# FFN 1: half of a group's products between the halves of the older group's rounding

## The edit

On VectorE the products of a group are now two calls of two sequences each. The first call of group i stands between `rounded(i-1, 0)` and `rounded(i-1, 1)`, where all four products used to stand at the head of the next iteration. On ScalarE the third and fourth gate function of group i stand between `clip(i-1, 0)` and `clip(i-1, 1)`. For the first group the first products come ahead of `stats4(2)`. No instruction is added or removed, and TensorE's and GpSimd's programs stay as they are.

```diff
@@ ScalarE, ffn1
                 input_magnitudes(1)
+                silu(0, 2)
+                silu(0, 3)
                 for i in range(1, B // GROUP + 2):
 
-                    if i <= B // GROUP:
-                        silu(i - 1, 2)
-                        silu(i - 1, 3)
                     if i >= 2:
@@
                     if i <= B // GROUP:
                         clip(i - 1, 0)
+                    if i < B // GROUP:
+                        silu(i, 2)
+                        silu(i, 3)
+                    if i <= B // GROUP:
                         clip(i - 1, 1)
@@ VectorE, ffn1
-                def products(g):
-                    if g:
+                def products(g, pair):
+                    if g and pair == 0:
                         dve.wait_ge(f["p1"], hidden_count(g - 1, GROUP - 1, 4))
-                    for j in range(GROUP):
+                    for j in (2 * pair, 2 * pair + 1):
@@
                 input_scales(1)
+                products(0, 0)
                 stats4(2)
                 for i in range(1, B // GROUP + 2):
                     if i <= B // GROUP:
-                        products(i - 1)
+                        products(i - 1, 1)
@@
                     if i <= B // GROUP:
                         rounded(i - 1, 0)
+                    if i < B // GROUP:
+                        products(i, 0)
+                    if i <= B // GROUP:
                         rounded(i - 1, 1)
```

## The program it belongs to

```python
def fake_quant_nvfp4(x, global_scale):
    xb = x.reshape(sh[:-1] + (sh[-1] // BLOCK, BLOCK))
    amax = jnp.max(jnp.abs(xb), axis=-1, keepdims=True)
    sc = jnp.clip(amax / FP4_MAX * global_scale, 0.0, FP8_MAX)
    sc8 = sc.astype(jnp.float8_e4m3fn).astype(jnp.float32)
    dq = sc8 / global_scale
    safe_dq = jnp.where(dq == 0.0, 1.0, dq)
    a = jnp.clip(jnp.abs(xb) / safe_dq, 0.0, FP4_MAX)
    q = jnp.sign(xb) * _FP4_VALS[jnp.digitize(a, _FP4_MIDS)]
    return (q * dq).reshape(sh)
...
gate_out = nvfp4_linear(x, gate_w, s_in[0])
up_out = nvfp4_linear(x, up_w, s_in[0])
hidden = jax.nn.silu(gate_out) * up_out
return nvfp4_linear(hidden, down_w, s_in_down[0])
...
x = x + _L1_ffn_ref(_layernorm(x, axis=-1), ...)
```

## Baseline

| | |
|---|---|
| time before, median of 3 runs | 798.98 us (791.98 to 799.16) |
| profiled execution, its own time | 796.89 us |
| its span | 795.1 us |
| granted TensorE clock, mean | 0.792 |
| VectorE busy | 479.2 us (60%) |
| ScalarE busy | 433.5 us (55%) |
| GpSimd busy | 301.9 us (38%) |
| TensorE matmuls busy | 542.9 us (68%) |
| products (line 1968), 16 | 741 to 752 ns each, first start 381.2, last 462.1 us |
| gate functions (line 1100), 16 | 667 to 687 ns each, first start 379.0, last 461.3 us |

### Its profile

The page is one execution under the profiler, slowest core; times in us unless marked ns, Lnnn a source line. Parts: engine busy times, 40 slices in busy tenths (PEclk is TensorE's granted clock), DMA queues, the critical chain, the costliest instruction groups (busy, mean ns, idle before and its releaser), DMA issues.

```text
span 795.1 us, 18435 instructions
## 1 busy us (share of the span) xinstructions
PE 542.9 (68%) x5619; PEld 361.5 (45%) x5619; DVE 479.2 (60%) x1400; ACT 433.5 (55%) x1045; POOL 301.9 (38%) x551
## 2 busy tenths in 40 slices
PE   5899999869997788883332224999994148872442
PEld 4577777655565555552010112556552135651231
DVE  2678777606443477674877763566766743326763
ACT  2767777644432366565576646455552024445774
POOL 2344544434654134322344356343412034324410
PEclk9999999968997589895555555798998558896556
DMA  8733333300001243430000001333320024550001
GB/s 226 217 76 76 71 67 79 75 1 1 0 11 30 62 99 91 107 82 10 1 0 0 0 1 49 89 95 78 89 71 11 0 70 126 143 129 0 0 2 53
DMA packets 102631, 47.54 MB, mean 60 GB/s; under 512 B 82160, under 2 KB 92080, under 8 KB 102448
## 3 DMA queue, kind: packets, MB, share of 16 engines
q1 hardware_dynamic: 102576, 46.87, 23.7%
HBM read 26.92 MB, written 19.92 MB: 59 GB/s over the span
## 4 chain that ended last, share of the span: by engine, by line
PE 30%; issue 26%; DVE 13%; POOL 9%; ACT 7%; DMA 5%; DVEq 4%; POOLq 3%; SPq 2%; ACTq 1%
PE bank L524 3%; PE bank L458 3%; PE bank L827 3%; DMA scratch_q<-q_parts 2%; DMA stacks<-scratch_q 2%; PE bank L473 2%; PE bank L565 2%; PE bank L800 2%; PE bank L802 2%; POOL tmp_a L1372 2%; DVE mx L1788 2%; PE bank L604 2%; PE bank L490 1%; DVE small L1598 1%; DVE xn L1764 1%
## 5 line engine op out<-in xcount | busy, mean ns | idle before, releaser
L963 ACT ACTIVATE probs<-bank 128x512 f32<-128x512 f32 x160 | 90.9, 595 | 51.8 <-PE bank L494 47.1
L1788 DVE TENSOR_REDUCE mx<-bank 128x4 f32<-128x512 f32 x160 | 103.9, 684 | 20.2 <-PE bank L473 19.5
L1405 POOL CAST q_parts<-resid 128x128 bf16<-128x128 f32 x48 | 14.3, 298 | 96.5 <-DVE resid L1804 96.3
L524 PE MATMUL bank<-probs,v_slot 128*9 128x128 f32 x1024 | 46.6, 304 | 2.6 <-ACT probs L963 0.6
L560 PE MATMUL bank<-w_ident,xn 128*128 128x128 f32 x64 | 21.6, 337 | 32.9 <-DVE xn L1764 16.2
L1804 DVE SCALAR_TENSOR_TENSOR resid<-bank,w_bias_cols,q_parts 128x128 f32<-128x128 f32 x48 | 16.8, 350 | 43.3 <-ACT q_parts L1013 43.2
L490 PE MATMUL bank<-stacks 48*128 48x128 bf16 x512 | 40.4, 231 | 2.8 <-DVE shift_t L1825 2.6
L494 PE MATMUL bank<-shift_t,pick_bf 64*128 64x128 bf16 x512 | 40.2, 230 | 0.0
L722 PE MATMUL bank<-wgu_q,yq_t 128*128 128x512 bf16 x16 | 9.9, 622 | 42.7 <-DVE v L1968 39.9
L1036 ACT ACTIVATE att<-bank 128x512 f32<-128x512 f32 (+1 forms) x48 | 25.1, 523 | 23.1 <-PE bank L524 21.0
L1344 POOL TENSOR_TENSOR stats<-stats,half_neg 128x1 f32<-128x1 f32 x32 | 17.5, 548 | 47.3 <-DVE stats L1759 47.1
(11 more groups left out here) (305 smaller groups left out, 1716.2 us busy)
## 6 DMA issues: line engine op xcount, KB each, us to landing
stacks<-scratch_k SPq DMA_DIRECT2D x64, 96.0 KB, 2.2
stacks<-scratch_q SPq DMA_DIRECT2D x64, 96.0 KB, 2.2
scratch_k<-k_parts SPq DMA_DIRECT2D x48, 96.0 KB, 1.8
scratch_q<-q_parts SPq DMA_DIRECT2D x48, 96.0 KB, 2.0
scratch_k<-k_parts SPq DMA_DIRECT2D x48, 64.0 KB, 1.7
scratch_q<-q_parts SPq DMA_DIRECT2D x48, 64.0 KB, 1.7
stacks<-scratch_k SPq DMA_DIRECT2D x16, 192.0 KB, 2.6
stacks<-scratch_q SPq DMA_DIRECT2D x16, 192.0 KB, 2.5
```

What stands on the lines that cost most here:

```text
L524: last = mm(bank[4][32 * j:32 * j + w, cols], v, probs[:, (s * U + u) % 4, j * T:(j + 1) * T], start=layer < 3, stop=True, skip_group_chec ...
L963: activation(probs[:, slot, :], bank[2 + u % 2][:, :], ACT.Tanh if layer == 3 else ACT.Exp, scale=float(d) ** -0.5).then_inc(sm["p"], 1)
L1788: top_ = reduce(mx[:, sM, at * UNIT:(at + 1) * UNIT], bank[u % 2][:, :].rearrange("p (h k) -> p h k", h=UNIT), AX.X, ALU.max)
```

## Timing with the edit

Run time went down by 0.79%.

| | before | after |
|---|---|---|
| time, median of 11 runs each | 795.64 us (790.84 to 799.68) | 789.41 us (784.26 to 793.38) |
| ratio | | 0.9921, 95% interval 0.9891 to 0.9950 |
| profiled span | 795.1 us | 791.6 us |
| stretch of this feed-forward part, from the second group's input scales to the fourth group's last rounding | 101.93 us | 94.90 us |

The ratio is a gain of about 6.3 us (4.0 to 8.7 by the interval), faster by 0.8%. The stretch in the last row starts with VectorE's maximum over the second group's inputs (376.44 us before, 380.84 us after) and ends where the fourth group's rounding is done and the next layer's first `resid` starts (478.37 and 475.74 us). It is 7.03 us shorter. The single after-profile entered the stretch 4.40 us late, in code ahead of the change that is the same in both kernels, and ran 0.9 us shorter behind it, so its span is only 3.5 us shorter.

A forecast was written before the change was run, and what follows sets the result against it. No engine is full; a ring of waits between VectorE and ScalarE sets the pace. Four groups' gains of 0.8, 1.5, 1.9 and 3.4 us total 7.6 us, less half a microsecond for contention: 792.0 us, likely 786.5 to 797.0.

The forecast's parts named there:

- The main cause: Second half of a group's products: VectorE's 2.77 us idle wait for ScalarE's two gate functions goes, as both are ready before.
- second turn: Second group: hidden scales start some 2.6 us earlier, but input scales wait for a later normalization; about 1.5 us kept.
- first group, earlier products: First group: VectorE's products start earlier, about 0.8 us gained.
- third turn: Third group: no statistics and no further input scales stand in the way; about 1.9 us gained.
- fourth turn: Fourth group: the gate-function wait vanishes, no next group follows, and the hidden scales keep the whole of about 3.4 us.
- contention of VectorE with GpSimd: Whole feed-forward part: overlaps of VectorE with GpSimd shift, costing half a microsecond.
- The step that missed: Second group: input scales, at 420.15 before, wait for ScalarE's normalization ending near 418.5, so only about 1.5 us is kept.
- The other side: ScalarE and GpSimd close the ring; three groups each turn 1.25 us later, kernel about 803 us; no separate chance given.

## Afterwards

### Why the prediction was right

It said 792.0 us and a gain of 7.0 us; the kernel took 789.41 us and gained about 6.3 us, and the baseline itself was measured 3.3 us lower with more runs (795.64 after 798.98 us). The gain lies inside 1%, as given the most chance. The time came out 2.6 us under the forecast because of the baseline (3.3 us), less 0.7 us that the gain was put too high. That the gain itself was hit so closely is in part luck, as told under contention below.

**The main cause.** VectorE no longer waits for the third and fourth gate function. It had idled 2.77, 3.65 and 3.65 us before the second pair of products in the second, third and fourth group, because ScalarE reached those gate functions only behind the older group's second clip, and 0.77 us in the first group. After the change it does not idle there. The stretch from the second group's input scales to the fourth group's last rounding fell from 101.93 to 94.90 us with VectorE's busy time unchanged (79.5 and 79.3 us). Of the 10.8 us of waiting that went, 4.1 us came back as other waits of VectorE: 1.64 us before the input scales in the second turn and 2.44 us more before the third group's rounding (a turn is the time from the start of one group's rounding to the start of the next group's). Two kernels show which part of the edit does it. With ScalarE's gate functions moved alone the stretch shrank by 3.63 us (ratio 0.9960). With VectorE's products moved alone TensorE's matmuls started early too, but VectorE still waited 2.93 us for the gate functions in the second group and 3.75 us in the third and fourth, and the kernel was not faster (ratio 1.0028, 1.0007 to 1.0048). The two together give 7.03 us.

**The terms of the sum**, measured between the starts of the groups' first roundings:

| step | gain said | gain measured |
|---|---|---|
| first group, earlier products | 0.8 us | 0.99 us |
| second turn | 1.5 us | 1.26 us |
| third turn | 1.9 us | 1.72 us |
| fourth turn | 3.4 us | 3.06 us |
| contention of VectorE with GpSimd | -0.5 us | about 0 in all, contained in the turns above |
| this part in all | 7.1 us | 7.03 us |

**The step that missed** is the reason given for the second turn: that the next inputs' normalization on ScalarE holds up VectorE's input scales, and that this alone takes back a part of the gain. The chain that leads there was right: the later second clip delays GpSimd's rescaling, then the turned hidden values, then ScalarE's work on the inputs, and the profile after names the wait for the normalization (1.64 us). But with the normalization moved well ahead VectorE still idled 1.29 us, now for GpSimd's rescaled inputs, and the turn shrank only from 25.39 to 25.13 us. What stood behind both was ScalarE's clip of the next inputs, which comes behind the copies of the turned hidden values. With the inputs clipped ahead of the copies the idle time vanished and the second and third turn shrank to 24.78 and 21.21 us (25.39 and 22.50 after the change alone). The size of the term was nearly right because the two waits end within 0.4 us of each other.

**The third turn** was said to have no statistics and no further input scales in its way and to gain about 1.9 us; it gained 1.72 us. But 3.65 us of waiting went there, and the prediction names nothing that takes back the rest. ScalarE's clip of the next inputs does, as in the second turn: VectorE's wait before the third rounding grew from 3.27 to 5.71 us. GpSimd's scaling of the group's products started at 445.99 us, behind its rescaling of the inputs, although VectorE's hidden scales were done at 444.84 us, and ScalarE's magnitudes came only behind the gate functions of the same inputs. With the inputs clipped first the wait was 3.55 us.

**The fourth turn did not keep the whole** of its gain, as the prediction had it in that step. Its hidden scales start 4.42 us earlier against the rounding before them (8.44 instead of 12.86 us), which is more than the 3.4 us said: 3.65 us of waiting went, and the first operation of the third rounding, no longer beside GpSimd, took 1.23 instead of 1.99 us. With the new order in this turn alone that operation stayed at 1.99 us, and the turn gained 2.31 us instead of 3.06 us. But the hidden scales now run beside GpSimd's rescaling of the older group, and two small operations took 0.94 us each instead of 0.29 and 0.23 us, which gives back 1.36 us. The Trainium skill, page "SBUF — State Buffer", section "Who interferes with whom", states that some forms of VectorE's operations, scalar ones among them, can share one pair of ports with GpSimd's, and that whoever comes second is then blocked for the whole of the other's instruction. The rows agree: a GpSimd operation took about 1.0 us there, and each of VectorE's small ones beside it stretched to 0.94 us.

**Contention** was put at half a microsecond of loss. It cost 1.36 us in the fourth turn and 0.81 us in the second, where the rounding of the inputs now runs beside GpSimd. But operations that no longer met GpSimd became shorter elsewhere by about as much (0.76 us in the third rounding, 1.04 us in the hidden scales of the second and third turn, 0.40 us in the input scales of the second turn), so that the term came to nothing. The four groups' terms were together put 0.6 us too high (7.6 against 7.03 us). The two misses cancel; that the sum hit to a tenth is luck.

**The other side** was that ScalarE and GpSimd close the ring (the cycle of waits that leads from one group to the next), so that the later second clip costs 1.25 us in each of three turns and the kernel takes 803 us. It did not come about: with the change the second clip started 1.1 us later against the rounding in the second turn, and even with ScalarE's gate functions moved alone, where it started 3.1 us later, each of the three turns was shorter than before (25.71, 23.54 and 20.10 us against 26.65, 24.22 and 22.12 us). Its mechanism is real as a brake in the second and third turn, as the kernel with the inputs clipped first shows.

**What stays open.** The product move alone measured slower by 0.6 to 3.8 us in the whole time, the stretch longer by only 0.23 us; where the rest would lie was not located, and profiles of single executions differ by some microseconds ahead of the changed part. That GpSimd is what stretches VectorE's operations is read from their overlap in the rows; no kernel here takes GpSimd's work away to test it.

### What to carry to other kernels

When an engine that works in order does short work for one group behind long work for another, look at which of the two its neighbour waits for, and put that one between the halves of the other; here the producer's order carried the gain (3.63 us of 7.03 us alone), and moving the consumer alone gained nothing. Then expect to keep a part (here 7.0 of 10.8 us of removed waiting): walk the ring once more with the new times, for each turn by itself, as the wait that ends last in a turn is soon another one. A row names only the wait that came last; before acting on it, look for a second that ends just ahead of it (here 0.4 us), or removing the first buys only that difference.

### What the runs showed of the hardware that was not expected

- A 128x128 scalar operation of VectorE took 0.23 to 0.29 us alone and 0.94 us beside GpSimd's back-to-back operations of about 1.0 us, one such stretch for each operation. A rounding operation of 128x1024 grew by about the same, from 1.23 to 1.99 us. So GpSimd's rescaling cost VectorE more by the number of operations beside it than by their work. The maximum over 128x2048 took 2.29 us beside GpSimd (414.77 us, after) as well as alone.
- Stretches of this kernel whose program was not edited repeated within 0.02 us from one profile to another (22.81 and 22.82 us, 21.81 to 21.83 us, 6.12 and 6.13 us), while whole times of one kernel spread over 9 us (790.84 to 799.68). A change of 0.3 us could be read in the turns, where the interval of the times was 5 us wide.
